# Two conditioned layers on one core: the order of the second layer's set-up for two batch elements

**Profiler page.** How to read it: one execution, slowest core, us unless ns; L and a number is a source line. 1 busy time by engine, 2 the same in 40 slices (tenths; PEclk the granted TensorE clock), 3 DMA queues, 4 the chain that set the end, 5 groups by cost and what they waited for, 6 DMA issues and landing times.

```text
span 237.0 us, 4518 instructions
## 1 busy us (share of the span) xinstructions
PE 180.2 (76%) x1640; PEld 107.6 (45%) x1644; DVE 169.1 (71%) x494; ACT 158.3 (67%) x346; POOL 71.3 (30%) x112
## 2 busy tenths in 40 slices
PE   0223369699575896559786986999999999889894
PEld 0202335676332343126453543765655665544763
DVE  3758779999688979897776694877977887342511
ACT  4798999676986866956137623765865775786141
POOL 8031231019222153971129990101110110130210
PEclk9999999776989799958999995699999999999999
DMA  5999100000000000000002340321000000000011
GB/s 140 410 427 362 52 0 0 3 1 0 0 1 0 3 0 0 1 0 0 3 1 93 97 81 23 48 53 22 3 5 2 5 3 5 2 3 0 0 47 44
DMA packets 4635, 11.50 MB, mean 49 GB/s; under 512 B 1283, under 2 KB 2788, under 8 KB 3974
## 3 DMA queue, kind: packets, MB, share of 16 engines
q1 hardware_dynamic: 3654, 10.03, 12.7%
q0 software_dynamic: 960, 1.19, 2.1%
HBM read 8.23 MB, written 0.52 MB: 37 GB/s over the span
## 4 chain that ended last, share of the span: by engine, by line
PE 38%; DVE 28%; ACT 14%; POOL 10%; issue 7%; DMA 1%; SPq 0%; DVEq 0%; ACTq 0%; POOLq 0%
DVE negmax L1384 7%; PE ps L1793 6%; POOL KS L345 6%; PE ps L1538 5%; PE ps L1549 5%; PE ps L1732 2%; ACT PT L807 2%; PE ps L1829 2%; DVE mx L1265 2%; PE ps L1773 2%; PE ps L1823 2%; DVE bnst L923 1%; ACT junk L623 1%; DVE amax L1308 1%; ACT xhat L594 1%
## 5 line engine op out<-in xcount | busy, mean ns | idle before, releaser
L1384 DVE TENSOR_REDUCE negmax<-ps 128x1 f32<-128x384 f32 (+3 forms) x96 | 51.2, 594 | 14.1 <-PE ps L1734 14.0
L807 ACT ACTIVATE PT<-ps 128x1024 f32<-128x1024 f32 x40 | 39.6, 1031 | 20.7 <-PE ps L1779 20.5
L1549 PE MATMUL ps<-k_b 128*128 128x512 bf16 x119 | 34.2, 449 | 6.6 <-DVE prod L1318 4.4
L1732 PE MATMUL ps<-KS,QS 48*128 48x128 bf16 (+3 forms) x128 | 32.2, 321 | 1.4 <-DVE negmax L1384 0.8
L1773 PE MATMUL ps<-QS,KS 51*128 51x512 bf16 (+3 forms) x128 | 24.9, 315 | 1.6 <-DMA QS<-nmT 1.6
L1549 PEld LDWEIGHTS ps<-k_b 128*128 128x128 bf16 x119 | 13.0, 113 | 24.7 <-issue 8.1
L1733 PE MATMUL ps<-k_b 64*128 64x128 bf16 x128 | 24.2, 229 | 0.0
L1734 PE MATMUL ps<-k_b 64*128 64x64 bf16 x128 | 21.7, 198 | 0.0
L402 POOL TENSOR_TENSOR rstd<-veps,mhalf 128x4 f32<-128x4 f32 x8 | 8.4, 1046 | 40.6 <-DVE veps L930 38.0
L1793 PE MATMUL ps<-PT,V 128*9 128x512 f32 (+3 forms) x256 | 20.4, 434 | 0.0
L402 POOL TENSOR_TENSOR rms<-vms,mhalf 128x4 f32<-128x4 f32 x10 | 10.8, 1079 | 27.5 <-DVE vms L1130 27.2
(11 more groups left out here) (242 smaller groups left out, 452.4 us busy)
## 6 DMA issues: line engine op xcount, KB each, us to landing
w<-in_wa SPq DMA_DIRECT2D x2, 1152.0 KB, 9.4
lw<-in_l_w SPq DMA_DIRECT2D x1, 1280.0 KB
brow<-in_bcast_rows SPq DMA_DIRECT2D x1, 1152.0 KB, 15.4
mw<-in_main_w SPq DMA_DIRECT2D x1, 1024.0 KB, 12.5
KS<-part POOLq DMA_DIRECT2D x12, 64.0 KB, 3.4
QS<-part SPq DMA_DIRECT2D x12, 64.0 KB
cw<-in_cond_w SPq DMA_DIRECT2D x1, 576.0 KB, 4.0
xs<-in_x SPq DMA_DIRECT2D x1, 512.0 KB, 5.9
```

Source lines behind the costliest of these rows:

```text
L807: nc.scalar.activation(PT[n % 2][:, s, :], bank(2 * (use % 2), 2), ACT.Exp).then_inc(S["p_ready"], 1)
L1384: V.tensor_reduce(negmax[n % 2][:, qt, h0:h0 + nh], bank(S_BANKS[k % 3])[:, 0:nh * w].rearrange("p (h w) -> p h w", w=w), AX.X, ALU.max, n ...
L1549: T.matmul(bank(bk).rearrange("p (r n) -> p r n", n=P), ident_b, ident_b.unsqueeze(1).to_broadcast([P, NT, P]), start=True, stop=True)
L1732: T.matmul(dst, QS[b][rows, h, tok(qt)], KS[b][rows, h, 0:w], start=True, stop=False)
```

**Timings so far.**

| | before |
|---|---|
| median of 3 runs | 238.95 us |
| profiled execution | 238.84 us, span 237.0 us |
| TensorE busy | 180.2 us (76%) |
| VectorE busy | 169.1 us (71%) |
| ScalarE busy | 158.3 us (67%) |
| GpSimd busy | 71.3 us (30%) |
| share of the chain that ended last | PE 38%, DVE 28%, ACT 14%, POOL 10%, issue 7% |

**Reference program.**

```python
xn = _layernorm(x, g1, be1)
xm = xn * (1.0 + sc_a[:, None, :]) + sh_a[:, None, :]
qkv = (xm @ Wqkv).reshape(b, t, 3, H, hd).transpose(2, 0, 3, 1, 4)
q, k, v = qkv[0], qkv[1], qkv[2]
scores = jnp.einsum('bhqd,bhkd->bhqk', q, k) * hd ** (-0.5)
scores = jnp.where(causal, scores, -jnp.inf)
attn = jax.nn.softmax(scores, axis=-1)
x = x + gt_a[:, None, :] * (out_of_heads(attn, v) @ Wproj + bproj)
```

**Modification.** GpSimd normalises element 1 instead of ScalarE, and it issues element 1's key transfers and adds the projection's bias later, between the splits of the maxima. ScalarE copies element 0's second parts and picked rows before it does anything for element 1. VectorE splits element 1's two sides at the end of group 0 and in group 1. TensorE projects element 1's two sides after items 9 and 11 of group 0, and its values after the first item of group 1; element 1's columns are transposed after all picks of group 0. The picks of group 1 move to items 3, 5, 7 and 10.

```diff
-PICK_AT = (2, 4, 6, 8)
+PICK_AT = (3, 5, 7, 10)
+SIDE_AT = (9, 11)
...
 GpSimd
             pool.wait_ge(S["x2_ready"], B)
             pool.wait_ge(S["ln_root"], 3 * B)
+            for t in range(NT, B * NT):
+                ins = nc.gpsimd.tensor_scalar(xhat[:, t, :], xs[:, t, :], bnmv[:, t, 0:1], rstd[:, t:t + 1],
+                                              ALU.subtract, ALU.mult)
+            ins.then_inc(S["xhat_ready"], 1)
             for b in range(B):
                 nc.gpsimd.memset(V1[b][:, :, :, HD:HD + 1], 1.0).then_inc(S["v_ones"], 1)
-                pool.wait_ge(S["stack_init"], B)
-                stack_parts(pool, b, 1)
-
-            pool.wait_ge(S["gated"], 4 * B)
-            pool.wait_ge(S["xhat_ready"], B)
-            for b in range(B):
-                nc.gpsimd.tensor_tensor(xs[:, tiles(b), :], xs[:, tiles(b), :], over_tiles(bproj_g[:, b, :]), ALU.add
-                                        ).then_inc(S["biased"], 1)
+            pool.wait_ge(S["stack_init"], B)
+            stack_parts(pool, 0, 1)
...
             for n in range(N_GROUPS):
                 split_maxima(n)
+                if n == 0:
+                    stack_parts(pool, 1, 1)
+                if n == 1:
+                    pool.wait_ge(S["gated"], 4 * B)
+                    pool.wait_ge(S["xhat_ready"], B)
+                    for b in range(B):
+                        nc.gpsimd.tensor_tensor(xs[:, tiles(b), :], xs[:, tiles(b), :], over_tiles(bproj_g[:, b, :]),
+                                                ALU.add).then_inc(S["biased"], 1)
...
 ScalarE (the loop over b before, with its calls in this order now)
+            first_part(0, 0)
+            first_part(0, 1)
+            second_part(0, 0)
+            second_part(0, 1)
+            picked(0, 0, 0, 1, 4)
+            picked(0, 1, 0, 3, 6)
+            modulate_columns(1, 0)
+            value_rows(0)
+            picked_second(0)
+            picked_second(1)
+            picked_second(2)
+            first_part(1, 0)
+            picked_second(3)
+            first_part(1, 1)
+            value_rows(1)
...
                 copy_maxima(n - 1)
+                if n == 1:
+                    second_part(1, 0)
+                    second_part(1, 1)
...
 VectorE
-            ln_bias(1, 2 * B + 2)
...
-                    if n == 0 and i == 1:
-                        split_rest(1)
-                    if n == 0 and i == 5:
+                    if n == 0 and i == len(S_ITEMS) - 1:
+                        split_rest(1, (0,))
+                    if n == 1 and i == 1:
+                        split_rest(1, (1,))
+                    if n == 1 and i == 5:
                         split_last(1)
...
 TensorE
-            project_rows(0)
+            project_side(0, 0)
+            project_side(0, 1)
+            project_values(0)
...
-            pe.wait_ge(S["xhat_ready"], 2)
-            to_columns(bank(1), lambda t: xhat[:, NT + t, :], S["xhatT_pe"])
             for low in range(2):
                 for i in range(2):
                     pick(0, low, i, 2, 4 + 2 * low + i).then_inc(S["picked_pe"], 1)
-            project_rows(1)
+            pe.wait_ge(S["xhat_ready"], 2)
+            to_columns(bank(1), lambda t: xhat[:, NT + t, :], S["xhatT_pe"])
...
                         low, side = divmod(v, 2)
+                        if v == 1:
+                            pe.wait_ge(S["xmT_ready"], B)
...
+                    if n == 0 and i in SIDE_AT:
+                        project_side(1, SIDE_AT.index(i))
+                    if n == 1 and i == 0:
+                        project_values(1)
```

More of the change, by code:

```diff
@@ L776, in picked_second, with first_part, second_part, value_rows @@
                 picked(1, low, i, 4 + v + 1, PICK_BANKS[v % 2])
[L778 to L796, removed]
+            def first_part(b, i):
+                act.wait_ge(S["qk_pe"], 2 * b + i + 1)
+                nc.scalar.activation(part[b][i][0][:, :], bank(2 + i), ACT.Copy,
+                                     scale=QK_SCALE[i]).then_inc(S["part0"], 1)
+            def second_part(b, i):
+                act.wait_ge(S["rest_ready"], 2 * b + i + 1)
+                nc.scalar.activation(part[b][i][1][:, :], rest[b][i][:, :], ACT.Copy).then_inc(S["part1"], 1)
+            def value_rows(b):
                 act.wait_ge(S["v_pe"], b + 1)
@@ L1352, in _, with split_rest @@
                     ln_apply(list(range(NT)), 2 * B + 1, S["xhat_ready"])
-            ln_bias(1, 2 * B + 2)
-            def split_rest(b):
-                for i in range(2):
+            def split_rest(b, sides=range(2)):
+                for i in sides:
                     dve.wait_ge(S["part0"], 2 * b + i + 1)
@@ L1673, in pick, with project_side, project_values @@
                                 start=(p == 0), stop=(p == 2))
-            def project_rows(b):
+            def project_side(b, i):
                 pe.wait_ge(S["xmT_ready"], b + 1)
                 a = LW[("Wqk0", "Wqkv")[b]][0]
[L1678 to L1682, removed]
+                if b:
+                    pe.wait_ge(S["rest_ready"], i + 1)
+                T.matmul(bank(2 + i), lw[:, a + i * D:a + (i + 1) * D], xmT[b][:, :],
+                         start=True, stop=True).then_inc(S["qk_pe"], 1)
+            def project_values(b):
                 a = LW["Wqkv"][0]
```

**Estimate beforehand.** The bound was the chain of waits opening the second layer, about 123 to 147 us. The transposition's 3.6 us gain plus a little from the bias made 4.2 us off: 234.7 us, range 232.4 to 236.9.

**Outcome.** Faster: a run takes 1.0% less time than it did.

The kernel after took 235.62 us (median of 4 runs, 234.79 to 236.83), the kernel before 238.32 us beside it (4 runs, 237.28 to 239.03). The ratio is 0.990, with a 95% interval of 0.9862 to 0.9939: 1% faster. The profiled execution took 236.31 us, with a span of 234.5 us against 237.0 us. TensorE is busy for 177.8 us, VectorE for 169.7 us, ScalarE for 157.0 us and GpSimd for 74.7 us; in the chain GpSimd's share falls from 10% to 4% and that of transfers rises from 1% to 3%.

A forecast was written before the change was run, and what follows sets the result against it.

The forecast's parts named there:

- The first scores start near 127.6 us: Start of the second layer: without ScalarE's normalisation and TensorE's projections in front, first scores some 4.4 us earlier than 132.02 us.
- TensorE becomes the limit within group 0, and the split comes at 136.5 us: Group 0: projections among and behind the scores, last scores near 136 us, maxima split at 136.5 instead of 141.72 us.
- The transposition of the maxima comes at 139.3 us: After group 0's split: values' projection and one side still precede it; 139.3 instead of 142.87 us, 3.6 us gained.
- The moved work for element 1 fits into the wait for the transfer: Behind the transposition: ScalarE's and VectorE's moved work should fit into this wait; the 3.6 us gained carries to the end.
- A little more from the bias: Before group 0's split: GpSimd no longer adds the bias there, which may add a little to the 3.6 us gained.
- The way to no change: GpSimd's normalisation at 1.25 us a tile holds first scores to 130 us; about 1.2 us left, 237.8 us; within 1%: 0.13.
- the sum: The main estimate for GpSimd's normalisation of element 1: 1.3 to 2 us for four tiles, ready near 126.3 us.

**Why the prediction was right, and by how much it missed.**

It was forecast that the time falls by 4.2 us to 234.7 us; it fell by 2.7 us to 235.62 us, 1% with an interval of 0.6 to 1.4%, which leaves open whether it is over 1%. That the level was missed by only 0.9 us where the fall was missed by 1.5 us is luck: with one more run the median of the kernel before was 238.32 instead of 238.95 us. The main cause of the gain: element 0's first row maxima are split and transposed earlier, because ScalarE's normalisation of element 1 no longer stands in front of the copies that the picks need, nor TensorE's projections of element 1 in front of the first scores, nor GpSimd's key transfers for element 1 and its bias in front of the split. Traces are compared here from the start of GpSimd's root of element 1's variance, which nothing changed. Counted so, the first score came 3.34 us earlier, the split of group 0's maxima 4.58 us, their transposition 3.13 us, the first exponentials 1.67 us, and the split of group 2's, behind which the rhythm is the old one, 2.25 us earlier. Point by point:

- *The first scores start near 127.6 us.* They started at 128.44 us. The picks ended at 126.60 us, as forecast, but GpSimd's normalisation had been sized at 1.3 to 2 us from its 128x512 operations and took 3.75 us; TensorE waited 1.25 us for it. With ScalarE normalising behind both of its copies of element 0's parts the first score came 0.62 us earlier, and VectorE's copies of the picked keys were the limit then; that kernel took 234.98 us.
- *TensorE becomes the limit within group 0, and the split comes at 136.5 us.* It came at 136.84 us. TensorE was busy for 8.10 of the 9.00 us from 132 to 141 us (7.87 before), and the chain that ended last stays on it from 129.43 to 139.00 us.
- *The transposition of the maxima comes at 139.3 us.* It came at 139.50 us, 3.37 us earlier than before by the traces' own clocks.
- *The moved work for element 1 fits into the wait for the transfer, so that what is won at the transposition is won at the end.* This is the step that failed. VectorE's and ScalarE's work did fit; the transfer itself did not keep its 1.89 us. GpSimd now issues element 1's key transfers right behind the split, beside the transfer of the maxima, which took 3.54 us. With these key transfers held back and nothing else changed it took 1.89 us, and the first exponentials came 1.63 us earlier, 3.30 us earlier than in the kernel before, where 3.6 us had been forecast. (That kernel as a whole took 237.29 us: the same transfers then ran beside that of group 2's maxima, for which TensorE waited 2.24 us, and held up group 4's first score for 0.82 us.) The prediction knew that these issues moved; it did not ask what they would run beside.
- *A little more from the bias.* The bias was not on the path any more; GpSimd was idle for 2.21 us before the split. But 0.6 us seems to come from elsewhere, from TensorE's clock: the interval between the splits of groups 1 and 2 shrank from 8.96 to 8.37 us, with the granted clock of that stretch at 0.89 before and 1.00 after. The new order is not what made it so: with the old order and GpSimd normalising, the same interval was 8.37 us at 1.00, and with the new order and ScalarE normalising between its copies 8.99 us at 0.89. The prediction had no term for this; that it made up for the bias is luck.
- *The way to no change: GpSimd takes 1.25 us a tile.* It took 0.94 us, nearer to this than to the 0.33 to 0.5 us of the sum, but most of the gain stayed.

Neither half of the change gains alone. With GpSimd normalising and the old order the kernel took 240.19 us (ratio 1.0085), because the 3.75 us stand in front of 24 key transfers and the bias on GpSimd's own path to the split. With the new order and ScalarE normalising between its copies of the first and the second parts it took 237.63 us (0.9994), where the copies of the second parts start 2.2 us later than in the kernel after and the first scores 1.3 us later. The two ratios add up to 1.008, and together they gave 0.990. What made the gain with GpSimd was not GpSimd's speed but that ScalarE was free at the right moment: with the new order and ScalarE normalising behind the second parts, 0.66 us later than in the kernel before, the ratio was 0.986 (0.9817 to 0.9902), and nothing shows it to be worse than with GpSimd.

**What to carry to other kernels.**

When the issue of transfers moves off the critical path, look for the small transfer that the path waits for and ask whether they now run beside it: here a 1.65 us slower transfer took back about half of what an earlier transposition had won. Put off, they collided here with a later transfer or came too late for the work that needs them, so price both ends before moving them. And before handing an operation to another engine, try it on the same engine a little later.

**What was not expected of the hardware.**

GpSimd's subtract and multiply with two per-row scalars took 0.94 us a tile for four 128x128 float32 tiles in a row, ScalarE's scale and bias 0.41 us, and the same operation on VectorE, for element 0, 0.28 us: a ratio of 3.4 between GpSimd and VectorE. VectorE's row, in the kernel after:

```profile
118.10 1.11 DVE L953 TENSOR_SCALAR xhat<-xs,bnmv,rstd 128x128 f32<-128x128 f32 x4
```

The Trainium skill ("GPSIMD Engine Reference", section "3.1 Elementwise — side-by-side cycle accounting") measures GpSimd 1.96 times slower than VectorE for an addition of 2048 float32 elements; for this operation and size the measurement here decides.

The clock's effect on one group could be read across kernels. These are windows from the split of group 1 to that of group 2: before, after, with the new order and ScalarE normalising behind its copies of element 0's parts, and with the old order and GpSimd normalising (the clock is the number behind the five engines). Group 1's and group 2's own work is the same in all; what GpSimd does beside it differs.

```profile
150.83:159.79 8.96, 8.78 (x146) 5.77 (x143) 6.61 (x13) 6.17 (x8) 0.84 (x5) 0.89 0.26 43
```

```profile
148.93:157.30 8.37, 7.99 (x146) 5.17 (x143) 6.57 (x13) 5.93 (x8) 3.27 (x7) 1.00 0.40 60
```

```profile
148.25:156.95 8.70, 8.24 (x146) 5.36 (x143) 6.55 (x13) 5.99 (x8) 3.28 (x6) 0.95 0.39 58
```

```profile
152.31:160.68 8.37, 8.05 (x145) 4.87 (x139) 6.65 (x13) 6.09 (x8) 0.84 (x4) 1.00 0.28 46
```

At a granted clock of 0.89 this group takes 8.96 us, at 0.95 8.70 us, at 1.00 8.37 us; with element 1's key transfers put off behind group 2 it was 8.91 us at 0.91, and with the new order and ScalarE normalising between its copies 8.99 us at 0.89. So the old order gave both 8.96 and 8.37 us, and the new one both 8.99 and 8.37 us: the length went with the clock and not with the order. By windows of each trace, the stretch at half clock (1.2 instead of 2.4 GHz) begins near 142.5 us before and 142.2 us after, in both while TensorE waits for group 0's maxima or their transfer, and it ends near 152.8 us before and 149.0 us after. What sets the group's length is how far this stretch reaches into it: 2.0 us before, 2.0 us with the new order and ScalarE normalising between its copies, 0.8 us with ScalarE behind them, under 0.1 us in the kernel after, and not at all with the old order and GpSimd. Why it ends where it does stays open. Executions of one kernel differ as well: of 24 of the kernel before, the shortest took 236.92 us at a mean granted clock of 0.942 and the longest 239.27 us at 0.928. So it is not shown that the 0.6 us between the traces of before and after comes from the change.
